# A recommendation tower in fp32 on one core: another planned order of all work, and other numbers of product buffers

**Profile.** One profiled execution on the slowest core, in us unless ns is written; L12 is line 12 of the kernel. 1 busy time (PEld: TensorE's weight loads), 2 busy tenths in 40 slices (PEclk: granted clock), 3 DMA queues, 4 the chain that ended last, 5 costly groups with the idle time before them and its releaser, 6 DMA issues. The chain is left out here.

```text
span 806.2 us, 16169 instructions
## 1 busy us (share of the span) xinstructions
PE 766.1 (95%) x4468; PEld 320.4 (40%) x4468; DVE 647.4 (80%) x769; ACT 606.5 (75%) x4620; POOL 572.8 (71%) x628
## 2 busy tenths in 40 slices
PE   2888889999999999999999999999999999999998
PEld 1556434334433333333334443343333443334333
DVE  1677577899987778999987888888888899999950
ACT  1657395898948769998967869879795779788822
POOL 6777777777777777777777777777777727786820
PEclk9999999999999999999999999999999999999999
DMA  5861221211222121111222121111132100100010
GB/s 130 238 226 35 47 47 27 47 28 27 49 54 54 27 54 27 27 27 27 57 54 54 27 54 27 27 27 28 28 81 53 28 3 0 28 2 1 2 28 1
DMA packets 27435, 36.45 MB, mean 45 GB/s; under 512 B 10608, under 2 KB 13856, under 8 KB 27344
## 3 DMA queue, kind: packets, MB, share of 16 engines
q0 software_dynamic: 16384, 16.81, 11.5%
q1 hardware_dynamic: 10672, 18.50, 7.7%
q10 hardware_dynamic: 288, 0.10, 0.1%
HBM read 26.97 MB, written 0.01 MB: 33 GB/s over the span
## 5 line engine op out<-in xcount | busy, mean ns | idle before, releaser
L849 ACT ACTIVATE cprods<-cprods 128x64 f32<-128x64 f32 x2236 | 535.4, 244 | 26.2 <-DVE cprods L955 25.5
L849 ACT ACTIVATION_READ_ACCUMULATOR cprods<-cprods 128x1 f32 x2236 | 425.4, 190 | 0.0
L579 POOL DMA_INDIRECT raw<-in_tbl,idx x352 | 332.9, 946 | 108.2 <-issue 105.2
L946 DVE TENSOR_TENSOR prods<-left,x 128x1024 f32<-128x1024 f32 (+2 forms) x328 | 314.1, 983 | 70.4 <-PE left L665 59.2
L664 PE MATMUL left<-x,w 64*128 64x512 f32 (+2 forms) x656 | 276.5, 523 | 5.8 <-DVE cprods L955 4.6
L665 PE MATMUL left<-x,w 64*128 64x512 f32 (+2 forms) x656 | 276.8, 524 | 0.0
L955 DVE TENSOR_TENSOR cprods<-left,kept 128x1024 f32<-128x1024 f32 x192 | 233.1, 1218 | 50.6 <-PE left L679 46.0
L678 PE MATMUL left<-w,x 64*128 64x512 f32 x384 | 207.3, 624 | 8.6 <-DVE cprods L955 7.0
L679 PE MATMUL left<-w,x 64*128 64x512 f32 x384 | 207.9, 626 | 0.0
L579 POOL DMA_INDIRECT kept<-in_tbl,idx x160 | 151.5, 947 | 51.9 <-issue 48.5
L664 PEld LDWEIGHTS left<-x,w 64*128 64x128 f32 x656 | 107.1, 188 | 146.0 <-issue 71.5
(11 more groups left out here) (47 smaller groups left out, 397.0 us busy)
## 6 DMA issues: line engine op xcount, KB each, us to landing
mixed<-x SPq DMA_DIRECT2D x48, 128.0 KB
raw<-in_tbl,idx POOLq DMA_INDIRECT x352
w<-in_w_pairs SPq DMA_DIRECT2D x5, 768.0 KB, 7.2
kept<-in_tbl,idx POOLq DMA_INDIRECT x160, 2.5
mixed<-x SPq DMA_DIRECT2D x16, 96.0 KB
w<-in_w_pairs SPq DMA_DIRECT2D x2, 640.0 KB, 5.2
w<-in_w_top SPq DMA_DIRECT2D x1, 1024.0 KB
w<-in_w_pairs SPq DMA_DIRECT2D x2, 448.0 KB, 3.4
```

The costliest lines, as they stand in the source:

```text
L579: pool.indirect_dma_start(rows, None, tables[2 * n + h], bass.IndirectOffsetOnAxis(ap=idx[:, i:i + 1], axis=0),).then_inc(landed, 16)
L849: last = nc.scalar.activation(one, one, ACT.Copy, accum_out=cz[:, c:c + 1])
L946: nc.vector.tensor_tensor(prods_both(q, wide), left_both(u, wide), by, ALU.mult).then_inc(prods_ready, 1)
```

**Starting point.**

| | us |
|---|---|
| median of the runs | 806.95 |
| profiled execution, its own time | 807.99 |
| span of the profile | 806.2 |
| TensorE (PE) busy | 766.1 |
| VectorE (DVE) busy | 647.4 |
| ScalarE (ACT) busy | 606.5 |
| GpSimd (POOL) busy | 572.8 |
| DVE busy, 100 to 780 us | 590.9 |

**Reference program.**

```python
e = jnp.stack([tbl_0[ids[:, 0]], ..., tbl_31[ids[:, 31]]], axis=1)   # 2048 x 32 x 64
idx_i, idx_j = np.triu_indices(32, k=1)
left = jnp.einsum('bpd,pde->bpe', e[:, idx_i, :], W)                 # W: 496 x 64 x 64
z = jnp.sum(left * e[:, idx_j, :], axis=-1)                          # 2048 x 496
h = jnp.concatenate([z, dense_ctx], axis=1)                          # 2048 x 512
h = jnp.maximum(h @ W_top1 + b_top1, 0.0)                            # 512 x 512
h = jnp.maximum(h @ W_top2 + b_top2, 0.0)                            # 512 x 256
y = h @ W_top3                                                       # 256 x 1
```

**Modification.** The planner and the rooms.

`schedule()` is rewritten. It keeps a clock for each engine with other durations, counts a cost for each change of TensorE's kind of work, and decides before each step which jobs (burst, turn, piece, fourth chunk) are done there, from how far VectorE is behind TensorE (`behind`), how many near products wait (`pending`) and how late the pieces are. Bursts are no longer tied to every fourth near step. The kind of the next step is chosen among those whose room is free by the plan. VectorE's sums of cross products are placed one by one. There are 7 rooms for near products, not 8, and 4 for cross products, not 3. In the last block 12 segments go to ScalarE from the 18th cross step on, as before, now by a name of its own. All engines read the order from one list of jobs. The arithmetic is the same. The diff, cut to its core:

```diff
+LATE_SEGS = 12
...
-PSLOTS = 8
-CSLOTS = 3
+PSLOTS = 7
+
+AHEAD = 3
+CSLOTS = 4
...
-    return EARLY_SEGS if t == LAST and k < EARLY else ACT_SEGS
+    return ACT_SEGS if t < LAST else EARLY_SEGS if k < EARLY else LATE_SEGS
+
+
+def TURN_BY(t, i):
+
+    return PAIRS * (t + (i + 8) / STEPS[t]) + 2
...
+    def change(to):
+        nonlocal pe, kind
+        if kind != to:
+            pe += {"x": 0.16, "z": 0.12}.get(to, 0.2)
+        kind = to
...
+    def sum_dve(where, most, until):
+        nonlocal dve
+        while for_dve:
+            t, k = for_dve[0]
+            cost = (64 * (SEGS - act_segs(t, k)) + 60) / 960
+            if len(for_dve) <= most and dve + cost > until:
+                break
+            dve += cost
+            dve_sums.setdefault(where, []).append(for_dve.pop(0))
+
+    def sums(where):
+        nonlocal pe, bursts
+        t = max(v for v in range(BLOCKS) if NSTART[v] <= BURST * bursts)
+        b = bursts - NSTART[t] // BURST
+        if CHUNK_END[t][1] == 2 * b:
+
+            sum_act(where, 0, sum(c >= (t, (8 - KEPT) * SUBS[t]) for c in [c[:2] for c in for_act]))
+            sum_dve(where, sum(c >= (t, (8 - KEPT) * SUBS[t]) for c in for_dve), 0)
+            pe += 0.9
+        jobs.setdefault(where, []).append(("sums", (t, b)))
+        pe = max(pe, near_done[BURST * bursts + 3] + 0.1)
+        change("z")
+        pe += 1.706 * WIDE[t] / BANK
+        bursts += 1
+        if 2 * b + 2 in CHUNK_END[t]:
+            take(WIDE[t])
...
+            return g // PAIRS == t or near > last_near[n] and len(here) > last.get(n, 0) + 3 \
+                and (n < KEPT or far >= (n - KEPT + 1) * SUBS[t])
...
-            since += 1
-            sum_up((t, i), CSLOTS)
-            done = len(PIECES[t - 1]) - len(todo)
-            if t < LAST and since == 5 and crossed and todo and near // BURST > spread * done:
-                make((t, i, 1))
-
-            if t == LAST and since == 2 and may_turn():
-                turn((t, i, 1))
-            elif t == LAST and since > 2 and crossed and todo and                     (i - MIRROR_FROM // 2) * len(PIECES[t - 1]) > done * (STEPS[t] - MIRROR_FROM // 2 - 6):
-                make((t, i, 1))
-                since = 0
+            if t == LAST and i == STEPS[t] - 2:
+                jobs.setdefault(where, []).append(("second", 0))
+                change("x")
+                pe = max(pe, folded[-1], side) + 0.45
+                take(WIDE[t])
+
+            while True:
+                behind = dve - pe
+                pending = NSTART[t] + near - BURST * bursts
+                may_sum = pending >= BURST and near_done[BURST * bursts + 3] < pe + 0.3
+
+                late = pending - 5 if may_sum and t else -9
+                made = len(PIECES[t - 1]) - len(todo)
+                slow = (i + 4) * (len(PIECES[t - 1]) + 0.5) / STEPS[t] - made if todo and crossed and side <= pe else -9
+                if pending >= PSLOTS and can_near or late >= 0 and behind > 2.2 - 0.5 * late and late >= slow:
+                    if may_turn() and side <= pe:
+                        turn(where)
+                    sums(where)
+                elif not crossed and bursts >= NSTART[t] // BURST and side <= pe \
+                        and len(act_done) >= CSTART[t] and act_done[CSTART[t] - 1] < pe:
+
+                    sum_dve(where, sum(c[0] == t for c in for_dve), 0)
+                    jobs.setdefault(where, []).append(("fourth", t - 1))
+                    change("x")
+                    pe += 0.112 * SUBS[t - 1]
+                    take(WIDE[t - 1])
+                    crossed = True
+                elif slow > 0 and behind > 2.2 - 0.7 * slow or slow > 2:
+                    make(where)
+                elif may_turn() and side <= pe and behind > 1.5 and len(turned) < TURN_BY(t, i):
+                    turn(where)
+                else:
+                    break
...
+            start, k = max(dve, pe + 0.96), CSTART[t] + far
+            choice = [(near_by - near, "near")] if can_near else []
+            if can_far and (k < CSLOTS or len(act_done) > k - CSLOTS and act_done[k - CSLOTS] + 0.1 <= start):
+                choice.append((far_by - far, "far"))
+            if can_mirror and (mirror < MSLOTS or folded[(mirror - MSLOTS) // 2] + 0.1 <= start):
+                choice.append((mirror_by - mirror, "mirror"))
+            what = max(choice)[1] if choice else "far" if can_far else "mirror"
...
+                pe = max(pe, ready_x[t * PAIRS + (n if m is not None else 4 * n + 3)]) \
+                    + max(0.858 * WIDE[t] / BANK, 0.43)
+                sum_dve(where, CSLOTS, pe + 0.1)
+                dve = max(dve, pe + 0.1) + (2 * WIDE[t] + 66) / 960
+                near_done.append(dve)
...
-            if here[-1] >= NEARS[t] or near % BURST:
-                continue
-            b = near // BURST - 1
-            since = 0
-            dve += reduce
-            waiting, reduce = 0, 0
-            if may_turn():
-                turn((t, i, 2))
-            if b == 0:
-                sum_up((t, i), 0)
-            pe += 1.706 * WIDE[t if b else max(t - 1, 0)] / BANK + 0.38
-            if not crossed:
-                cross[t, i, 3] = True
-                crossed = True
-                pe += 0.7
...
+            def serve(where):
+                for what, which in JOBS.get(where, []):
+                    if what == "turn":
+                        turn(which)
+                    elif what == "piece":
+                        top(*which)
+                    elif what == "sums":
+                        burst(*which)
+                    elif what == "fourth":
+                        fourth(which)
+                    else:
+                        second()
...
                 for i, k in enumerate(ORDER[t]):
-                    for place in range(2):
-                        serve((t, i, place))
+                    serve((t, i))
                     if k >= NEARS[t] + CROSSES[t]:
                         mirror(t, k - NEARS[t] - CROSSES[t])
                     elif k >= NEARS[t]:
                         cross(t, k - NEARS[t])
                     else:
                         near(t, k)
-                    if k >= NEARS[t] or k % BURST != BURST - 1:
-                        serve((t, i, 3))
-                        continue
-                    serve((t, i, 2))
-                    b = k // BURST
-                    for r in range(2 * b - 2, 2 * b):
-                        if r >= 0:
-                            reduce(t, r)
-                        elif t >= 1:
-                            reduce(t - 1, r + ROUNDS[t - 1])
-                    serve((t, i, 3))
...
 
             nc.vector.memset(cz[:, 0:BANK], 0.0).then_inc(cz_clear, 1)
             for t in range(BLOCKS):
-                for k in ORDER[t]:
+                for i, k in enumerate(ORDER[t]):
+                    for v, c in DVE_SUMS.get((t, i), []):
+                        sum_cross(v, c)
                     if k < NEARS[t]:
                         near(t, k)
                     elif k >= NEARS[t] + CROSSES[t]:
                         mirror(t, k - NEARS[t] - CROSSES[t])
                     else:
-                        if len(later) == CSLOTS:
-                            while later:
-                                sum_cross(*later.pop(0))
                         cross(t, k - NEARS[t])
-                        later.append((t, k - NEARS[t]))
-                    if k < NEARS[t] and k % BURST == BURST - 1:
-                        while later:
-                            sum_cross(*later.pop(0))
-            while later:
-                sum_cross(*later.pop(0))
+            for v, c in DVE_SUMS.get((BLOCKS, 0), []):
+                sum_cross(v, c)
```

More of the change, by code:

```diff
@@ L141, in act_segs @@
 def act_segs(t, k):
-    return EARLY_SEGS if t == LAST and k < EARLY else ACT_SEGS
+    return ACT_SEGS if t < LAST else EARLY_SEGS if k < EARLY else LATE_SEGS
+def TURN_BY(t, i):
+    return PAIRS * (t + (i + 8) / STEPS[t]) + 2
 def schedule():
-    order, turns, pieces, cross, sums, waiting, reduce = [], {}, {}, {}, {}, 0, 0
-    pool, pe, dve, act = 4.0, 0.0, 0.0, 0.0
-    turned, landed, left_done, acc_done, to_sum, folded = [], [], [], [], [], []
+    order, jobs, act_sums, dve_sums = [], {}, {}, {}
+    pool, pe, dve, act, side, kind = 4.0, 0.0, 0.0, 0.0, 0.0, None
+    turned, landed, ready_x, left_done, act_done, folded = [], [], [], [], [], []
+    near_done, for_act, for_dve, bursts = [], [], [], 0
     crossed_at = [0] * BLOCKS
+    def change(to):
[3 more added lines that the diff above has]
+        kind = to
     def land(g):
@@ L166, in land, with take @@
         pool += 2.5 * SUBS[t]
-        landed.append(pool + 2.5)
+        landed.append(pool + 2.0)
+    def take(wide):
+        nonlocal act, side
+        act = max(act, pe + 0.1) + 0.2 + wide / 1200
+        side = act + 0.1
     def turn(where):
-        nonlocal pe, act
+        nonlocal pe
```

(204 more changed lines are left out.)

**Predicted.** TensorE and VectorE were taken to wait for each other in turn through `left`'s three slots. Of VectorE's 66.6 us idle time at most about 25 us could be had; half, 12 us, gave 795 us, range 783 to 809.

**Outcome.** New time over old: 0.9967, so close to no change.

The kernel after the change takes 805.0 us (median of 9 runs, 803.92 to 805.4), beside 807.29 us before (9 runs, 806.71 to 808.45). The ratio is 0.9967, with a 95% interval of 0.9958 to 0.9975: 2.3 us less, where 12 us less was forecast. The profiled execution has a span of 803.4 us, against 806.2 us.

A forecast was written before the change was run, and what follows sets the result against it.

The forecast's parts named there:

- Neither engine alone sets the pace between 100 and 780 us: Between 100 and 780 us TensorE (0.86 us a step) and VectorE (1.22 us a product) alternately wait through `left`'s three slots.
- VectorE's idle time of 66.6 us is what can be removed: VectorE's 73 waits after TensorE's side work, 37.8 + 28.8 = 66.6 us, were what the change could reduce, though not wholly.
- TensorE's work is 280 of 300 us between 300 and 600 us, so 3 to 4% are to be had: From 300 to 600 us, steps 178, bursts 60, turns and pieces 42 us; at most about 25 us gain over 680.
- Half of that comes back, 12 us: Of at most about 25 us to be had over 680 us, half was expected as gain: 12 us, so 795 us.
- By not piling a turn onto a burst: Side work placed where VectorE has a backlog, turns kept off bursts, would remove VectorE's idle time; no separate size given.
- The start and the tail stay: The start (gathers and weights) and the tail of the last 26 us were expected to remain as before.
- Seven rooms for near products might cost: Less room between product and burst makes TensorE wait, 0.2 us at some 87 bursts: about 824 us; slower given 0.18.

**Why the prediction was wrong.**

The change rewrote the plan of all work on one core, and 12 us less was forecast (795 us) where 2.3 us less were measured (805.0 us, ratio 0.9967, 0.9958 to 0.9975). The time lies in the range, and the sign is right, but the range of 783 to 809 us also held no gain at all. The step that failed is the term of the sum: that half of the idle time counted would come back, 12 us.

**The main cause.** The forecast wanted to win VectorE's idle time, but what counts in this kernel is TensorE's time, and the new order took almost nothing off it. The time from the first matmul of each job (a step, a burst, a turn or a piece) to the first of the next can be split in three: the shortest length seen for that kind of job (own work), what a following job of another kind adds at least (change of kind), and the rest (waiting). Before, TensorE had 690.7 us of own work, 23.0 us of changes of kind and 81.5 us of waiting; after, it had 690.6, 21.0 and 80.6 us. That is 3.0 us less in all, close to the 2.8 us between the spans of 806.2 and 803.4 us. Which engine counts was tried by taking work from each in the changed kernel. With 53 us of VectorE's sums left out it took 804.4 us, the same. With these and 58 us of GpSimd's foldings left out it still took 803.1 us. With 31 us of TensorE's perceptron left out it took 788.8 us, 16.2 us less, and in the fourth of the five blocks 10.4 us less work made the block 10.3 us shorter. It is not so everywhere: in the third block 7.7 us less work gave 0.6 us, for the larger part because TensorE then waited for gathered rows. VectorE's products, of 1.22 us each, stayed whole in every run, so how much of TensorE's 80.6 us of waiting they cause is not shown.

**Point by point.**

- *Neither engine alone sets the pace between 100 and 780 us.* Half right. Where several steps follow each other, VectorE's products can set the pace: two steps start 1.13 us apart where 0.86 us is TensorE's own time. But of 305 full-width steps that another step follows directly, 124 took no more than 0.90 us and only 32 more than 1.09 us. Over a whole round of steps and side work TensorE is the fuller engine: in the fourth block before the change it had 178.5 us of work and changes in 186.5 us, where VectorE was busy 158.9 us.
- *VectorE's idle time of 66.6 us is what can be removed.* This counted the wrong idle time. VectorE's wait behind a burst is the shadow of TensorE's work. After the change it was still 73 waits, 62.0 us, and when VectorE's sums were lightened it grew to 101.8 us and the kernel did not move. What can be won is TensorE's waiting. The trace's list of waits shows only some of it, since the rows of matmuls overlap.
- *TensorE's work is 280 of 300 us between 300 and 600 us, so 3 to 4% are to be had.* The sum is about right, with its 42 us for turns and pieces, which no row had shown: TensorE's waiting was 17.9 us there before. Of this 11.2 us lay in waits under 0.15 us each, most of them restarts after VectorE had freed one of the three slots of `left`. That all of it could be had was not shown.
- *Half of that comes back, 12 us.* This is the step that failed. In that stretch 17.9 us became 16.5 us. Over the whole kernel 7.5 us of waiting went after the first 100 us, and 6.6 us came anew in the first 100 us. The half had no row behind it: it was not asked whether the waiting can be taken away without new cost.
- *By not piling a turn onto a burst.* The planner does pile them: the diff makes a turn directly before a burst when it may, and it did so 58 times where the old order had 55. That could have been read in the diff. Nor did the opposite help: with 57 turns moved one step away from their bursts the kernel took 808.3 us, 9.9 us more for changes of kind against 6.3 us less waiting.
- *The start and the tail stay.* The start did not: the first block became 3.1 us longer. The tail did: from the first matmul of the last block's own perceptron to the end of the span it was 27.5 us before and 27.8 us after. That the stretch from the last step on became 1.5 us shorter comes from one burst of 1.85 us that now stands ahead of that step.
- *Seven rooms for near products might cost.* They did not: with eight and three rooms under the new planner the kernel took 805.6 us, ratio 0.9975 (0.9965 to 0.9986), which these runs do not tell from the 0.9967 with seven and four.

The Trainium skill, Perfetto Trace Analysis, "Identifying the Most-Contended Engine", warns that matmul busy time doesn't tell how near TensorE is to its limit, and names the weight loads' busy share among the better signs. The first half holds here: in the changed kernel matmuls were busy 99.9% of the time between 400 and 600 us, where the fourth block still has 9.1 us of waiting. The second does not: the weight loads were busy 40% of that time, while own work and changes filled 95% of the block. What served was the spacing of matmul starts.

**Another suspicion, tested and dropped.** After the change GpSimd's 16 foldings of the last block run almost without a gap from 677.3 to 772.8 us, where before they started at 659.6 us with 19.0 us of gaps. It looked as if a late start had eaten the gain. With the foldings cut by 3.6 us each the kernel took 803.7 us, and with the mirror steps (the last block's steps whose products GpSimd folds) started 18 us earlier it took 805.5 us, so it had not.

**What stays open.** Why the first block became longer was not tried; kernels with the same order there had 75.1 to 76.5 us for it, against 73.4 us in the one profile of the kernel before. By the split of single profiles the gain lies in the second block (2.8 us) and in the last block with the tail (3.8 us), less what the first and the fourth lost; no run isolates it. And a limit that the forecast did not ask for stands close behind: in both kernels GpSimd issued its 512 gathers 1.25 us apart almost without a pause, from 3.8 us to 644.0 us before and 645.8 us after. How much of TensorE's waiting a better order could win before TensorE stands waiting for these rows was not tried.

**What to carry to other kernels.**

When two engines wait for each other through a short ring of buffers, ask first which of them has more work in a whole round, side work included, and count only the waiting of that one as something to win, and no more of it than the inputs allow, here the gathered rows. Measure it by the spacing of its instructions' starts against the shortest spacing of the same kind, not by busy time or by the other engine's idle time. And price a reordering on both sides: each job moved away from its neighbour costs a change of kind, here more than the wait it saved.

**What the runs showed of the hardware.**

- Back-to-back steps start 0.43 us per pass of 512 columns. After a wait for another engine, or after work of another kind, the first pass takes 0.50 to 0.54 us until the next starts (344.65 to 345.16, 348.15 to 348.69). The weight loads' rows differ in the same way: in a running row the next weight load starts with the matmul before it (348.69 for both), and after a wait it starts together with its own matmul (348.15 for both). The Trainium skill, TensorE: Matmul & The Clock Gate, "Step-by-step: what each phase is for", says that TensorE pulls weight loads ahead of matmuls in flight. The trace agrees for running rows, and this 0.1 us is what the first pass took more where the load was not ahead.
- Moving 57 turns by one step added 9.9 us of changes of kind, 0.17 us for each.
- GpSimd's gathers started 1.25 us apart, 0.95 us busy and 0.30 us between them, in both kernels.
- Each of GpSimd's foldings took 5.9 us, in all kernels that had them whole, whether it waited in between or not.
